# First layer's output projection, statistics, router, coefficients and soft experts in one block; operands of attention loaded during the projection

## The diff under test

- The blocks a0o, m0, r0, c0, e0, n1 and n1b of the first layer become one block, soft_layer. Its work beside the items (n: transposes of the attention's output, y: output projection, t: transposes of the normed tokens, l: router, k: transposes of the coefficients, back: transposes of the result) is put between the items of the batch before, by SoftShape.tasks; for batch 0 it stands ahead of the first item. Reciprocal roots are Newton steps on VectorE from an integer guess, in place of ScalarE's Sqrt.
- The coefficients go to DRAM as 16 rows of 512 and come back spread over 64 partitions each; GpSimd multiplies them onto the silu (shares). The selector matmul, its bf16 parts and one VectorE product go away.
- finish(b) norms batch b's result into xn1 and takes the statistics of that, so that layer 1's projection begins without n1 and n1b.
- The weights of the soft layer load at the start of the kernel. The wait for the zero fills of slots and results stands ahead of layer 0's projection, no longer behind it.
- The operands of unit 0 load inside the projection block for the attentions of layers 0, 1 and 3; the group 0 memsets of layer 3 move from VectorE to GpSimd in that block.
- In the causal attention the slots (row maxima of the next unit) are spread over the steps by width, no longer evenly.

The diff, cut to its core:

```diff
+                if c == 3:
+                    for i in range(4):
+                        sp.wait_ge(stored[i], 16)
+                if c >= 3:
+                    load_early(sp, c)
...
+    def slot_width(self, s):
+        j, qt, kh = self.slots[s]
+        return min(CH, (qt + 1) * P - kh * CH) if self.causal else CH
+    def slots_before(self, n):
+        whole, n = divmod(n, self.n)
+        fixed = P
+        steps = [CH - self.off(hq, kb) + fixed for hq, kb in self.steps]
+        slots = [self.slot_width(s) + fixed for s in range(len(self.slots))]
+        share, count = sum(steps[:n]) * sum(slots), 0
+        while sum(slots[:count + 2]) * sum(steps) <= share:
+            count += 2
+        return whole * len(slots) + count
...
+    def load_early(self, sp, c):
+        self.load_qk(sp, 0, range(2 * (c - 3), min(2 * (c - 2), len(PAIR_PARTS))))
...
-            load_qk(0)
...
                     .then_inc(v_stored[half], 16)
+                if c == 3:
+                    for i in range(RING):
+                        sp.wait_ge(stored[i], 16)
+                if c >= 3:
+                    operands.load_early(sp, c)
...
+            operands.preset(nc.gpsimd, 0)
...
+    def load_early(self, sp, c):
+        if c == 3:
+            sp.wait_ge(self.cleared, 2)
+        self.load(sp, 0, 0, range(3 * (c - 3), min(3 * (c - 2), 2 * len(PAIR_PARTS))))
...
+class SoftShape:
+    ITEMS = SoftWeights.ITEMS
+    PER = 2 * ITEMS
+    TOTAL = CHUNKS * ITEMS
+    END = TOTAL + PER
+    def __init__(self):
+        self.place = {}
+        for k in range(-1, self.END):
+            for task in self.tasks(k):
+                self.place[task] = len(self.place)
+    def tasks(self, k):
+        if k < 0:
+            yield from (("n", 0, 0), ("n", 0, 1), ("y", 0, 0), ("y", 0, 1), ("t", 0, 0), ("t", 0, 1), ("l", 0))
+            return
+        b, q = divmod(k, self.PER)
+        if b == 0 and q == 1:
+            yield from (("k", 0, 0), ("k", 0, 1))
+        ahead = {0: (("n", 0), ("n", 1)), 2: (("y", 0), ("y", 1)), 7: (("t", 0), ("t", 1)), 9: (("l",),), 14: (("k", 0), ("k", 1))}
+        if b + 1 < BATCH:
+            for kind, *half in ahead.get(q, ()):
+                yield (kind, b + 1, *half)
+        if q == 6 and b > 0:
+            yield "back", 2 * b - 1
+        if q == 16 and b < BATCH:
+            yield "back", 2 * b
...
+        @block.sync
+        def _(sp):
+            for c in range(CHUNKS):
+                b, half = divmod(c, 2)
+                wait_task(sp, ("k", b, half))
+                sp.dma_start(coef_dram[c], coefT[half][:]).then_inc(coef_stored[half], 16)
+                sp.wait_ge(coef_stored[half], 16 * (b + 1))
+                if c >= 2:
+                    sp.wait_ge(shared_out, (c - 1) * (ITEMS - 1))
+                for e in range(2):
+                    src = coef_dram[c].rearrange("(n e) t -> e n t", e=2)[e:e + 1]
+                    sp.dma_start(coef[half][64 * e:64 * e + 64], src.to_broadcast([64, ITEMS - 1, CH])).then_inc(coef_loaded[half], 16)
...
+            for k in range(-1, shape.END):
+                if 0 <= k < TOTAL:
+                    c, i = divmod(k, ITEMS)
+                    if i == 0:
+                        wait_task(te, ("t", c // 2, c % 2))
+                    if k >= 2:
+                        te.wait_ge(silu_done, k - 1)
+                    nc.tensor.matmul(g_ps[k % 2][:], weights.g[:, i, :], xnT[c % 4][:], start=True, stop=True).then_inc(g_ready, 1)
+                    if k >= 2:
+                        te.wait_ge(inter_done, k - 1)
+                    nc.tensor.matmul(u_ps[k % 2][:], weights.u[:, i, :], xnT[c % 4][:], start=True, stop=True).then_inc(u_ready, 1)
+                if 2 <= k < TOTAL + 2:
+                    down(k - 2)
+                for task in shape.tasks(k):
+                    spare(task)
...
+            def exponentials(b):
+                act.wait_ge(shifted_done, b + 1)
+                nc.scalar.activation(prob[:], prob[:], ACT.Exp).then_inc(exp_done, 1)
+            for k in range(-1, shape.END):
+                b, q = divmod(k, shape.PER)
+                if k < 0:
+                    for task in shape.tasks(k):
+                        take(task)
+                    exponentials(0)
+                    continue
+                c, i = divmod(k, ITEMS)
+                if i == 2 and c > 0 and c <= CHUNKS:
+                    act.wait_ge(down_done, c * ITEMS)
+                    if c >= 2:
+                        act.wait_ge(spare_ready, shape.place["back", c - 2] + 1)
+                    nc.scalar.activation(yT[:], y_ps[(c - 1) % 2][:], ACT.Copy).then_inc(y_copied, 1)
+                if k < TOTAL:
+                    act.wait_ge(g_ready, k + 1)
+                    if k >= 2:
+                        act.wait_ge(inter_done, k - 1)
+                    nc.scalar.activation(silu[k % 2][:], g_ps[k % 2][:], ACT.Silu).then_inc(silu_done, 1)
+                for task in shape.tasks(k):
+                    take(task)
+                if q == 10 and b + 1 < BATCH:
+                    exponentials(b + 1)
...
+        @block.gpsimd
+        def _(pool):
+            for k in range(TOTAL):
+                c, i = divmod(k, ITEMS)
+                if i == 0:
+                    continue
+                pool.wait_ge(silu_done, k + 1)
+                if i == 1:
+                    pool.wait_ge(coef_loaded[c % 2], 32 * (c // 2 + 1))
+                if k >= 2:
+                    pool.wait_ge(inter_done, k - 1)
+                nc.gpsimd.tensor_tensor(shares[k % 2][:], silu[k % 2][:], coef[c % 2][:, i - 1, :], ALU.mult).then_inc(shared_out, 1)
...
+            def add(task, tile0, which):
+                k = shape.place[task]
+                rows = x[:, tile0 * D:(tile0 + CPT) * D]
+                dve.wait_ge(spare_ready, k + 1)
+                nc.vector.tensor_tensor(rows, rows, bank(task)[:], ALU.add).then_inc(spare_done[k % 2], 1)
+                wait_task(dve, task)
+                for t in range(CPT):
+                    ins = nc.vector.bn_stats(stats[which][:, tile0 % KB + t, :], x[:, (tile0 + t) * D:(tile0 + t + 1) * D])
+                then(ins)
...
+            for part in range(5):
+                prepare(0, part)
+            for part in range(4):
+                choose(0, part)
+            for k in range(shape.END):
+                b, q = divmod(k, shape.PER)
+                if k < TOTAL:
+                    i = k % ITEMS
+                    dve.wait_ge(u_ready, k + 1)
+                    if k >= 3:
+                        dve.wait_ge(down_done, k - 2)
+                    if i == 0:
+                        dve.wait_ge(silu_done, k + 1)
+                        nc.vector.tensor_tensor(inter[k % 3][:], silu[k % 2][:], u_ps[k % 2][:], ALU.mult).then_inc(inter_done, 1)
+                    else:
+                        dve.wait_ge(shared_out, routed(k))
+                        nc.vector.tensor_tensor(inter[k % 3][:], shares[k % 2][:], u_ps[k % 2][:], ALU.mult).then_inc(inter_done, 1)
+                if b + 1 < BATCH:
+                    if q in (3, 4, 5, 6):
+                        prepare(b + 1, (0, 1, 2, 3)[q - 3])
+                    if q == 6:
+                        prepare(b + 1, 4)
+                    if q in (10, 11, 12, 13):
+                        choose(b + 1, q - 10)
+                if b > 0:
+                    if q == 7:
+                        add(("back", 2 * b - 1), (2 * b - 1) * CPT, 1)
+                    if q in (8, 9, 14, 15, 16):
+                        finish(b - 1, (8, 9, 14, 15, 16).index(q))
+                if q == 17 and b < BATCH:
+                    add(("back", 2 * b), 2 * b * CPT, 1)
...
+        soft = SoftWeights(nc, early, "e0", a)
...
+                soft.load(sp)
...
                 layer_stats(nc, "n0", x, mv, rstd)
-                project(nc, "p0", x, mv, rstd, a["L0_Wq"], a["L0_Wk"], a["L0_Wv"], scratch[0], scratch[1], scratch_v, ident, 16, 32)
                 with nc.Block() as block:
                     @block.sync
                     def _(sp):
                         sp.wait_ge(filled, 64)
-            maxed("a0", NarrowShape(True), D, scratch[0], scratch[1], scratch_v, None, a["L0_Wo"], None)
-            with nc.sbuf_tensor("logits0", [P, TILES * 16], FP32) as logits, nc.sbuf_tensor("coef0", [P, TILES, 96], BF16) as coef:
-                with nc.sbuf_tensor("xn0", [P, TILES * D], FP32) as xn0:
-                    layer_stats(nc, "m0", x, mv, rstd, dst=xn0, stats=stats)
-                    route(nc, "r0", xn0, a["L0_router"], 16, logits, ident)
-                top2_coefficients(nc, "c0", logits, descending[16], coef)
-                soft_experts(nc, "e0", x, mv, rstd, a["L0_gate"], a["L0_up"], a["L0_down"], a["L0_sgate"], a["L0_sup"], a["L0_sdown"],
-                             coef, (a["select"], a["ident_bf"]), ident)
+            with ExitStack() as inner:
+                shape = NarrowShape(True)
```

(125 more changed lines are left out.)

408 lines of the change are left out of this document (178 added, 230 removed).

## The program it belongs to

```python
# layer 0 attention: 16 heads of width 8, causal softmax; then
out @ Wo.T
# layer 0 feed-forward, x normed, T = 4096 tokens, E = 16 experts of width 64, K = 2
shared_out = silu(x @ shared_gate_w) * (x @ shared_up_w) @ shared_down_w
router_probs = softmax(x_flat @ router_w)
topk_probs, topk_idx = top_k(router_probs, K)
coeff = einsum('tk,tke->te', topk_probs, one_hot(topk_idx, E))
inter = silu(x_flat @ g) * (x_flat @ u)          # for each expert
acc + inter @ d * c[:, None]
# layer 1 attention begins with a norm of its own on the normed input
x_n = (x - mu) * rsqrt(var + EPS_LN) * ln_gamma + ln_beta
qkv = x_n @ W_qkv + b_qkv
```

## The kernel as it stood

| | us |
|---|---|
| time, median of 3 runs (3746.58 to 3749.54) | 3749.47 |
| the profiled execution's own time | 3752.66 |
| its span in the profile | 3750.9 |
| PE busy | 3018.3 (80%) |
| DVE busy | 2639.2 (70%) |
| ACT busy | 2160.9 (58%) |
| POOL busy | 369.7 (10%) |

### Its profile

How to read it: one execution, slowest core, us unless ns; L and a number is a source line. 1 busy time by engine, 2 the same in 40 slices (tenths; PEclk the granted TensorE clock), 3 DMA queues, 4 the chain that set the end, 5 groups by cost and what they waited for, 6 DMA issues and landing times. The chain is left out here.

```text
span 3750.9 us, 52502 instructions
## 1 busy us (share of the span) xinstructions
PE 3018.3 (80%) x18416; PEld 1226.5 (33%) x18416; DVE 2639.2 (70%) x5952; ACT 2160.9 (58%) x2748; POOL 369.7 (10%) x535
## 2 busy tenths in 40 slices
PE   3799996697399999997599999986439998989836
PEld 2233334343212222223355555554322222222214
DVE  4799983445599999993466666641558888888831
ACT  2366664222237777776255555542239998989822
POOL 3000000000200000000000000002231010101123
PEclk8699997898679999998699999987769999999968
DMA  7432210000522111200000000011254222221102
GB/s 272 72 49 45 50 24 2 22 0 0 177 45 40 30 29 31 40 4 5 29 1 1 1 7 1 7 51 40 65 142 57 33 29 35 32 37 22 51 11 82
DMA packets 159657, 156.54 MB, mean 42 GB/s; under 512 B 46425, under 2 KB 126057, under 8 KB 156849
## 3 DMA queue, kind: packets, MB, share of 16 engines
q1 hardware_dynamic: 155312, 145.57, 18.3%
q0 software_dynamic: 4096, 7.78, 0.6%
HBM read 91.17 MB, written 62.00 MB: 41 GB/s over the span
## 5 line engine op out<-in xcount | busy, mean ns | idle before, releaser
L1173 ACT ACTIVATE a_probs<-a_scores 128x1024 f32<-128x1024 f32 (+3 forms) x896 | 791.3, 932 | 399.8 <-PE a_scores L1070 247.0
L1196 DVE TENSOR_REDUCE a_part_max<-a_slot_ps 128x1 f32<-128x512 f32 x1280 | 797.9, 682 | 49.8 <-PE a_slot_ps L1048 48.1
L2222 DVE TENSOR_TENSOR a_probs<-a_logit_ps,a_gate 128x1024 f32<-128x1024 f32 x512 | 602.0, 1218 | 121.7 <-ACT a_gate L2078 118.2
L1048 PE MATMUL a_slot_ps<-a_k_op,a_q_op 48*128 48x512 bf16 (+3 forms) x1792 | 579.6, 380 | 133.0 <-DMA a_k_op<-scratch_k 71.4
L2083 ACT ACTIVATE a_probs<-a_probs 128x2048 f32<-128x2048 f32 x256 | 488.0, 1906 | 8.4 <-DVE a_probs L2222 5.7
L1070 PE MATMUL a_scores<-a_q_op,a_k_op 51*128 51x512 bf16 (+3 forms) x1792 | 453.3, 362 | 8.0 <-ACT a_probs L1173 5.9
L1090 PE MATMUL a_o_ps<-a_probs,a_v_op 128*32 128x512 f32 (+3 forms) x3584 | 439.0, 562 | 1.1 <-ACT a_o_sb L1160 0.6
L1048 PEld LDWEIGHTS a_slot_ps<-a_k_op,a_q_op 48*128 48x128 bf16 x1792 | 150.3, 94 | 735.0 <-DVE a_part_max L1196 468.8
L1984 PE MATMUL a_logit_ps<-space 96*128 96x512 bf16 x1024 | 303.0, 386 | 74.5 <-DVE a_probs L2222 63.5
L2078 ACT ACTIVATE a_gate<-a_diff_ps 128x1024 f32<-128x1024 f32 x256 | 261.4, 1021 | 79.7 <-PE a_diff_ps L1984 72.9
L1997 PE MATMUL a_o_ps<-a_probs,a_v_op 128*32 128x512 f32 x2048 | 274.7, 608 | 6.9 <-DVE a_o_sb L2215 3.1
(11 more groups left out here) (398 smaller groups left out, 3771.0 us busy)
## 6 DMA issues: line engine op xcount, KB each, us to landing
scratch_v<-p_vpad SPq DMA_DIRECT2D x16, 1024.0 KB, 9.2
a_v_op<-scratch_v SPq DMA_DIRECT2D x32, 512.0 KB, 6.4
a_q_op<-scratch_q SPq DMA_DIRECT2D x384, 32.0 KB
a_k_op<-scratch_k SPq DMA_DIRECT2D x384, 32.0 KB
scratch_q<-p_parts SPq DMA_DIRECT2D x24, 384.0 KB, 7.2
scratch_k<-p_parts SPq DMA_DIRECT2D x24, 384.0 KB, 8.0
space<-scratch_k SPq DMA_DIRECT2D x192, 32.0 KB
space<-scratch_g SPq DMA_DIRECT2D x192, 32.0 KB
```

What stands on the lines that cost most here:

```text
L1048: nc.tensor.matmul(out[:, 0:width], q_op[g][r0:r0 + MAX_ROW, e, qt * P:(qt + 1) * P], k_op[g][r0:r0 + MAX_ROW, e, kh * CH:kh * CH + width] ...
L1173: nc.scalar.activation(probs[gs % NB][:, 2 * e:2 * e + 2, off:CH], scores[e][:, :, off:CH], ACT.Exp, scale=scale).then_inc(probs_done, 1)
L1196: nc.vector.tensor_reduce(part_max[u % 2][:, kh, col:col + 1], slot[:, 0:w], axis=AX.X, op=ALU.max).then_inc(slot_done, 1)
L2222: nc.vector.tensor_tensor(probs[gs % 4][:, m, :, :], logit_ps[m][:], gate[gs % 2][:], op) \
```

## Timing with the edit

The kernel now needs 1.7% less time.

The kernel after takes 3686.8 us, the median of 4 runs (3684.72 to 3688.24). Four runs of the kernel before beside it gave 3749.19 us (3746.58 to 3749.54). The ratio is 0.9827, with an interval of 0.9814 to 0.984: 62.4 us less.

A forecast was written before the change was run, and what follows sets the result against it. Where the change acts, order and not an engine was taken to bound the kernel. Block 75, early loads 10 and 12, slots 5, less 5 at the start: 97 us less, 3652 us, range 3618 to 3692.

The forecast's parts named there:

- The block: First attention's last copy to second layer's first transposed projection rows: 369 us before, 294 us forecast, 75 us less.
- Its head: Start of that stretch: first batch's projection, statistics, router and coefficients with their trip through DRAM, still serial, 44 us.
- its tail: End of that stretch: the last batch's norms, 17 us, and the entry of the next projection, 8 us.
- The middle: 72 items of three matmuls each, 2.6 us an item, 187 us, plus some 26 us for what moves between them.
- the stalls: Waits within that stretch, still serial by estimate: 12 us of the 294.
- the coefficient product on GpSimd: Among the items: a tile takes 1.18 us, below an item's 2.6 us and two items ahead of its use.
- The danger the prediction named: Broadcast coefficients, 2 MB per chunk, arrive late: 15 us of stall in each of eight chunks, 120 us, time 3773 us.
- The slots dealt out by width: Causal attention with its slots weighted by width: 5 us less.
- The start: First attention's early-load gain is given back: expert weights load first, projection waits for zero fills; 5 us more.
- The second attention: Its entry, 19.70 us after the projection's last copy, fetches its first unit only then; early operand loads save 10 us.
- The last attention: Early operand loads at the last attention: 12 us less.

## Looking back

### Why the prediction had the direction right and the gain too large

The prediction was 97 us less, 3652 us; the kernel took 3686.8 us, 62.4 less than before. It gave a chance of 0.95 to a gain that counts as faster; at 1.7% this gain stays under the 2% that it takes here, an outcome to which it gave 0.02.

**The main cause is overlap.** While an item's matmuls run, the next batch's output projection, statistics, router and coefficients are worked out between the items. With the new block kept but that work put behind each batch's last item, the kernel took 3747.3 us, no faster than before; its stretch from the first attention's last copy to the next projection's first transposed rows was 369.2 us, for 369.4 before and 307.2 after. The 62.0 us are three batches at 20.7, and TensorE's idle time makes up 51.3 of them (117.1 us for 65.8). With the old blocks back and all else of the change left in, the kernel took 3742.3 us.

**The block, 75 us forecast, 62 measured.** This is that stretch. Its head, the first batch's work up to its coefficients, was put at 44 us and took 45.3; its tail, behind the last result, at 25 and took 21.4. The middle was 187 us of items (a pair of experts or the shared one, for 512 tokens) and 26 of small matmuls between them, in all 213; TensorE was busy for 214.4 us there. That agreement is partly luck: in a run with GpSimd's product cut to 8 columns as many matmuls took 200.3 us, at a mean granted clock of 0.99 for 0.94, so some 14 us of it go with the lower clock, for which the prediction had no term. The term that was mis-sized is the stalls: 12 us forecast, 25.6 measured. The prediction judged the coefficient product on GpSimd by its own length, below an item's pitch, and it does fit (1.27 us of 2.58). It also took the product to be two items ahead of its use; that holds for TensorE, but VectorE takes it in the same item and stood waiting for it 41 times. What the prediction left out is that the product holds up VectorE, which works out the norms and choices that TensorE waits for. Timelines of VectorE and of GpSimd in the kernel after, 668 to 676 us, where both work at once (and, first, VectorE at 621 us, where GpSimd is idle):

```profile
621.63 0.17 DVE L2530 TENSOR_SCALAR e_var<-e_moments 128x8 f32<-128x8 f32 x1
...
668.40 1.19 DVE L2530 TENSOR_SCALAR e_var<-e_moments 128x8 f32<-128x8 f32 x1
669.63 0.17 DVE L2531 TENSOR_SCALAR e_guess<-e_var 128x8 int32<-128x8 int32 x1
...
670.44 0.69 DVE L2624 TENSOR_TENSOR e_inter<-e_shares,e_u_ps 128x512 f32<-128x512 f32 x1
671.05 1.12 DVE L2535 TENSOR_TENSOR e_trial<-e_guess 128x8 f32<-128x8 f32 x1
672.20 0.17 DVE L2536 SCALAR_TENSOR_TENSOR e_trial<-e_trial,e_var 128x8 f32<-128x8 f32 x1
...
673.21 2.14 DVE L2543 TENSOR_SCALAR e_xn<-x_sb,e_moments,e_root 128x128 f32<-128x128 f32 x8
```

```profile
668.31 1.26 POOL L2502 TENSOR_TENSOR e_shares<-e_silu,e_coef 128x512 f32<-128x512 f32 x1 [1.31 <-ACT e_silu L2485]
670.88 1.26 POOL L2502 TENSOR_TENSOR e_shares<-e_silu,e_coef 128x512 f32<-128x512 f32 x1 [1.31 <-ACT e_silu L2485]
```

The two instructions of 0.17 us that begin within a product take 1.19 and 1.12 us, and end at 669.59 and 672.17, 0.02 and 0.03 us behind the product (669.57, 672.14). With the product cut to 8 columns the same instructions keep to 0.17 us and VectorE is busy for 16.1 us less in the part among the items; TensorE's idle time there is 5.7 us, and the part takes 206.6 us for 240.5. Some of that gain may come from the shorter way from silu to the product; the run can't split it. TensorE can pay for a wait twice, as its matmuls may be slower behind it. Timeline of TensorE in the kernel after:

```profile
675.50 1.63 PE L2406 MATMUL e_spare_ps<-ident_sb,e_xn 128*128 128x128 f32 x8 [3.61 <-DVE e_xn L2543]
676.92 1.92 PE L2433 MATMUL e_g_ps<-e_xnT,e_g_w 128*128 128x512 f32 x2
678.63 1.34 PE L2436 MATMUL e_u_ps<-e_xnT,e_u_w 128*128 128x512 f32 x2
679.80 1.02 PE L2380 MATMUL e_y_ps<-e_inter,e_d_w 128*128 128x512 f32 x2
680.66 1.02 PE L2433 MATMUL e_g_ps<-e_xnT,e_g_w 128*128 128x512 f32 x2
```

After 3.61 us of waiting, the pair of matmuls of L2433 takes 1.92 us where it takes 1.02 three rows later. The granted clock was 0.50 from 677 to 679 us, the lower of its two levels (1.2 of 2.4 GHz), and 1.00 from 679.8 us. The danger the prediction named, coefficients that come late in each of eight chunks, did not show: behind the first wait of 11.2 us, TensorE's waits for products come to 7.9 us in all (16.9 - 11.2 + 2.2).

**The slots dealt out by width, 5 us less forecast, 9.5 us more measured.** The slots are the row maxima of the next unit, put between the steps of the causal attention. This step failed in its sign. The 5 us were put down without a reason. The first attention takes 469.3 us from its first maxima to its last copy with them and 459.8 without, before; with the even spread put back alone it took 459.9, and the kernel 3677.1 us. What grew is TensorE's wait for ScalarE's exponentials to free the scores' tile: 13.0 us in 38 waits, for 2.9 in 7 before and 3.1 in 7 with the even spread back. Why this spread sends TensorE to that wait more often was not tried.

**The start, 5 us more forecast, 9.5 measured.** The direction was right, and the expert weights and the zero fills were named; the longer projection was not. The early loads shorten the first attention's entry by 9.6 us (39.9 to 30.3). Against that the expert weights in the queue ahead of the last constants cost 8.3 us, the wait for the zero fills 6.0, and a longer end of the projection 4.9: some 9.5 us more at the first maxima (142.52 us for 133.00). With the weights moved behind the first attention's loads, the projection began 8.2 us sooner; the kernel's median was 3680.1 us, but its runs, 3668.95 to 3688.12, overlap those with the weights first.

**The second attention, 10 us less forecast, 5 measured.** The loads did save what was forecast, and more: from its block's begin to its first maxima it takes 40.1 us, for 52.9. The step that failed is a term put at nothing: what the early loads cost the projection in which they are issued. It takes 8.0 us longer (64.5 us for 56.5). SyncE issues the stores and the early loads in one queue; timeline of that queue, first its last store in the kernel before, then the kernel after, 956 to 970 us:

```profile
1000.45 1.30 SPq L169 DMA_DIRECT2D scratch_v<-p_vpad  x1
```

```profile
958.66 1.16 SPq L974 DMA_DIRECT2D a_q_op<-scratch_q  x1
959.86 0.97 SPq L974 DMA_DIRECT2D a_k_op<-scratch_k  x1
960.88 0.99 SPq L974 DMA_DIRECT2D a_q_op<-scratch_q  x1
...
963.52 0.30 SPq L974 DMA_DIRECT2D a_k_op<-scratch_k  x1
963.86 0.38 SPq L166 DMA_DIRECT2D scratch_q<-p_parts  x1
...
968.06 1.31 SPq L169 DMA_DIRECT2D scratch_v<-p_vpad  x1
```

The 24 early loads take 0.30 to 1.26 us each to issue, and stand ahead of the last stores; the last store is issued 55.9 us after the projection's begin (912.14), for 45.1 before (955.32). This was read from the queue and not tried by a run.

**The last attention, 12 us less forecast, about 18 measured.** The mechanism held and the size was half as large again: TensorE's wait for its first operands fell from 34.1 to 16.3 us. Its first difference matmul before and after:

```profile
2799.88 1.03 PE L1984 MATMUL a_diff_ps<-space 96*128 96x512 bf16 x2 [34.14 <-DMA a_v_op<-scratch_v]
```

```profile
2734.10 1.03 PE L1990 MATMUL a_diff_ps<-space 96*128 96x512 bf16 x2 [16.25 <-DMA a_v_op<-scratch_v]
```

No run takes the early loads of this attention out by themselves.

The sum forecast 97 us and got 62.4: 13 are missing in the block, 14.5 at the slots, 4.5 at the start and 5 at the second attention, and the last attention gave some 6 more than forecast. That is 31 of the 34.6; the profiled spans are 65.1 us apart, the medians 62.4, and most of what is left lies in that.

### What to carry to other kernels

When stages of one batch after another stand in a row around a busy engine, the gain of interleaving them is the serial part of each batch but the first; price it per batch and by the waits it removes, 20.7 us each here. Work put on GpSimd to run beside VectorE is not free because it fits into the pitch: look for VectorE's instructions on SBUF tiles in the same stretch, and count up to the rest of one product for each that can meet one (1.02 and 0.95 us in the two rows above). An early load that shares a queue with stores is to be priced by what it delays as well: here the loads saved 12.8 us at the second attention's entry and its projection ended 8.0 later. Whether loads behind the last store would do better was not tried.

### What the runs showed of the hardware

Which of VectorE's instructions GpSimd's product held depended on their operands, not on their size. In the part among the items, a product of two tiles in SBUF (e_second with descending) took 1293 ns in the mean of three, where it took 292 ns with the short GpSimd product, and the variance on 8 columns 683 ns for 172; the statistics of a tile (e_stats from x_sb) took 281 ns in both. The product of an SBUF tile with a PSUM tile (e_inter) took 687 ns in the mean in both; the one at 670.44 us was running when GpSimd's product began at 670.88, and neither was longer for it (0.69 and 1.26 us).

The Trainium skill, page "SBUF — State Buffer", section "Who interferes with whom", states that GpSimd shares a port pair with VectorE, that whichever takes it first holds it for its whole instruction, and that a VectorE instruction with at most one input in SBUF stays free of it outside the modes that use both ports. The trace agrees for the square of e_guess, with both inputs in SBUF (1.12 us for 0.17, ending 0.03 us after GpSimd), and for the instruction with a PSUM input (687 ns in both). The variance at 668.40 us has one input in SBUF and was held as well (1.19 us for 0.17); by this rule it ran in a mode that uses both ports, which the trace does not show.

The issue of an operand load took its queue 0.28 to 0.30 us at the second attention's entry (979 to 987 us). Among the projection's stores, the first three loads of each group of eight took 0.97 to 1.26 us and the last three 0.30 to 0.34.
